# A square root of one identity column at the end of ScalarE's program in each of eight stages

## The diff under test

After its last copy or activation of a stage, ScalarE takes the square root of one column of the identity matrix and writes it to one column of the scratch tile that otherwise holds the stage's roots. Nothing reads the result: the next stage writes the whole scratch tile anew. The same two lines go into all six stage functions, and so into all eight stages; a semaphore is counted up that nobody waits for.

```diff
         take_roots, take_rstd = rstd_steps(c, "a_", double=False)
+        root_ready = sem("root_ready")
         block = ctx.enter_context(nc.Block())
...
             copy_pt(c["batches"] - 1, NH - 1)
             copy_out(c["batches"] - 1, NG - 1)
+            nc.scalar.activation(c["tmp"][:, 1, 0:1], c["ident"][:, 0:1], ACT.Sqrt).then_inc(root_ready, 1)
...
                 pair_of_units(pair)
             pair_of_units(blocks // 2 - 1)
             copy_x(blocks - 1, 1)
+            nc.scalar.activation(c["tmp"][:, 1, 0:1], c["ident"][:, 0:1], ACT.Sqrt).then_inc(root_ready, 1)
```

## The computation

```python
x = L0_attn_a_x
x = x + attn_bias(_layernorm(x))        # stage 1, softmax attention with a bias
x = x + experts(_layernorm(x))          # stage 2, top-1 experts, gelu, a layer norm inside
x = x + linear_attn(_layernorm(x))      # stage 3, relu features, no softmax
x = x + experts(_layernorm(x))          # stage 4
x = x + attn_relative(_layernorm(x))    # stage 5, softmax attention, relative positions
x = x + gated_experts(_layernorm(x))    # stage 6, silu, softmax gate, top 2
x = x + causal_attn(_layernorm(x))      # stage 7, softmax attention, causal
x = x + gated_experts(_layernorm(x))    # stage 8

def _layernorm(x, axis=-1, eps=1e-05):
    m = jnp.mean(x, axis=axis, keepdims=True)
    v = jnp.var(x, axis=axis, keepdims=True)
    return (x - m) / jnp.sqrt(v + eps)
```

## The kernel as it stood

| what | value |
|---|---|
| time, median of 3 (lowest to highest) | 4081.55 us (4080.99 to 4086.42) |
| profiled execution: its time, its span | 4081.46 us, 4079.6 us |
| granted TensorE clock over the span | 0.974 |
| PE busy | 3740.0 us (92%) |
| DVE busy | 2783.5 us (68%) |
| ACT busy | 2337.3 us (57%) |
| table loads put down to L126 | 7, for 8 stages |
| starts of stages 2, 3, 5, 6, 7, 8 | 714.7, 842.8, 1316.9, 2473.3, 2732.6, 3841.0 us |

### Its profile

The page is one execution under the profiler, slowest core; times in us unless marked ns, Lnnn a source line. Parts: engine busy times, 40 slices in busy tenths (PEclk is TensorE's granted clock), DMA queues, the critical chain, the costliest instruction groups (busy, mean ns, idle before and its releaser), DMA issues. The chain is left out here.

```text
span 4079.6 us, 106969 instructions
## 1 busy us (share of the span) xinstructions
PE 3740.0 (92%) x33596; PEld 2803.0 (69%) x33612; DVE 2783.5 (68%) x10173; ACT 2337.3 (57%) x6378; POOL 1238.6 (30%) x1651
## 2 busy tenths in 40 slices
PE   4999998879978799999999998879999999999898
PEld 3666666667766688888888884437777777777554
DVE  6999998668867455555555556875666666666498
ACT  4999998422223455555555553226666676766422
POOL 2222221333322433333333321103333333333310
PEclk9999999999989899999999998989999999999899
DMA  5444443000000212222222210000000000000000
GB/s 109 40 39 39 39 39 29 3 9 0 0 4 6 24 24 23 23 23 23 23 23 23 23 16 9 0 22 2 2 1 1 1 1 1 1 1 1 10 21 21
DMA packets 130590, 71.71 MB, mean 18 GB/s; under 512 B 10512, under 2 KB 128688, under 8 KB 129840
## 3 DMA queue, kind: packets, MB, share of 16 engines
q1 hardware_dynamic: 130352, 69.29, 13.5%
HBM read 14.74 MB, written 4.19 MB: 5 GB/s over the span
## 5 line engine op out<-in xcount | busy, mean ns | idle before, releaser
L706 POOL TENSOR_SCALAR c_prob<-c_prob,c_share 128x128 f32<-128x128 f32 (+1 forms) x1024 | 424.3, 425 | 732.8 <-DVE c_share L834 731.2
L2126 ACT ACTIVATE r_prob<-banks,r_nmax 128x256 f32<-128x256 f32 x1024 | 405.4, 477 | 404.7 <-DVE r_nmax L2215 354.6
L2215 DVE TENSOR_REDUCE r_nmax<-banks 128x2 f32<-128x512 f32 x512 | 329.9, 686 | 412.2 <-PE banks L2347 412.2
L2339 PE MATMUL banks<-r_kt,r_spread 128*128 128x256 f32 x2048 | 487.6, 381 | 14.4 <-DMA r_stack<-r_parts 14.4
L391 ACT ACTIVATE a_prob<-a_sc,a_nmax 128x256 f32<-128x256 f32 x1024 | 449.8, 505 | 45.6 <-DVE a_nmax L466 42.2
L749 ACT ACTIVATE c_prob<-c_sc,c_nmax 128x128 f32<-128x128 f32 (+1 forms) x1024 | 452.5, 449 | 32.1 <-issue 30.6
L466 DVE CUSTOM_DVE_ANT_0 a_sc<-banks,a_bias 128x256 f32<-128x256 f32 x1024 | 386.4, 417 | 65.6 <-PE banks L569 53.6
L2339 PEld LDWEIGHTS banks<-r_kt,r_spread 128*128 128x128 f32 x2048 | 371.3, 191 | 55.5 <-issue 15.1
L824 DVE CUSTOM_DVE_ANT_0 c_sc<-banks,c_mask 128x128 f32<-128x128 f32 (+1 forms) x1024 | 303.2, 352 | 142.0 <-issue 53.7
L579 PE MATMUL banks<-ident,a_prob 128*128 128x128 f32 x2048 | 315.3, 277 | 28.3 <-ACT a_pt L400 17.4
L1280 DVE SCALAR_TENSOR_TENSOR g_fresh<-banks,g_weight,g_fresh 128x128 f32<-128x128 f32 x1024 | 289.3, 342 | 11.3 <-PE banks L1112 7.4
(11 more groups left out here) (287 smaller groups left out, 7840.4 us busy)
## 6 DMA issues: line engine op xcount, KB each, us to landing
a_stack<-a_parts SPq DMA_DIRECT2D x384, 64.0 KB
r_stack<-r_parts SPq DMA_DIRECT2D x384, 64.0 KB
x_stream<-in_x SPq DMA_DIRECT2D x8, 512.0 KB, 7.2
a_bias<-in_a_bias SPq DMA_DIRECT2D x4, 1024.0 KB, 8.7
out<-x_stream SPq DMA_DIRECT2D x16, 256.0 KB, 2.3
g_w<-in_g_w SPq DMA_DIRECT2D x2, 512.0 KB, 3.7
f_w<-in_f_w SPq DMA_DIRECT2D x4, 128.0 KB
g_w_in<-in_g_in SPq DMA_DIRECT2D x2, 256.0 KB, 2.4
```

The lines of the kernel that those rows point to most:

```text
L706: ins = nc.gpsimd.tensor_scalar(prob[:, at, span], prob[:, at, span], 0.0, share[:, at, t:t + 1], ALU.add, ALU.mult)
L2126: ins = nc.scalar.activation(prob[:, s % 4, i, :], ps_s[:, s % 4, i * SEQ:(i + 1) * SEQ], ACT.Exp, bias=nmax[:, s % 4, i:i + 1], scale=-1.0)
L2215: nc.vector.tensor_reduce(nmax[:, s % 4, :], ps_s[:, s % 4].rearrange("p (i k) -> p i k", i=2), AX.X, ALU.min).then_inc(m_done, 1)
L2339: nc.tensor.matmul(ps_s[:, s % 4, i * SEQ:(i + 1) * SEQ], spread[:, u, q0:q0 + UQ].rearrange("p q h t -> p (q h t)"), kt[:, u, :], start=i ...
```

## Forecast, written ahead of the run

Stage hand-overs were taken as set by the last of DVE's 1/sqrt chain, weights' DMAs and GpSimd presets. Gains of 0.6 and 0.1 less 0.5 gave 0.2 us off 4081.55, or 4081.3; predicted 4081.5 us, range 4078.5 to 4086.5.

## Measured

Run time stayed within half a per cent, down by 0.28%.

| | before | after |
|---|---|---|
| time, median (lowest to highest), 7 runs each on one chip | 4081.24 us (4080.62 to 4086.42) | 4069.97 us (4065.89 to 4076.09) |
| ratio, 95% interval | | 0.9972 (0.9961 to 0.9984) |
| span of the profiled execution | 4079.6 us | 4068.1 us |
| mean granted TensorE clock | 0.974 | 0.973 |
| table loads put down to L126 | 7 | 1 |

What follows compares the result with a forecast made beforehand.

Steps and rivals of the forecast that it cites:

- 0.6 us gained at the start of stage 5: Start of stage 5: DVE's wait for the root shrinks, its chain comes 0.7 us earlier, presets catch it; 0.6 us gained.
- 0.1 at those of stages 6 and 8: Starts of stages 6 and 8: taken to be held by their weights too, so only 0.1 us gained.
- 0.5 lost at the end of stage 6: End of stage 6: ScalarE's load and root last to 2732.05, past DVE's end at 2731.55; hand-over 0.5 us later.
- at most about 3.7 us: All ten DVE waits for the root, 7.0 us together: at most about 3.7 us can go, most not on the path.
- The chain: DVE's steps for 1/sqrt at stage 5's start: 0.7 us earlier, then caught by GpSimd presets again.
- stages 6, 7 and 8 start held by their loads: Starts of these stages: TensorE waits for weights, in stage 7 until 8.5 us in; earlier roots bring nothing there.
- The slower way that the prediction named: Work shifted by a fraction of a microsecond meets the clock throttle otherwise: 10 us lost, 4092 us; chance of slower 0.03.

## Afterwards

### Why the prediction missed: right about the table, and the gain was elsewhere

The prediction was a sum of hand-overs between stages: 0.6 us gained at the start of stage 5, 0.1 at those of stages 6 and 8, 0.5 lost at the end of stage 6, together 0.2 us and no change that can be measured, 4081.5 us with a range from 4078.5 to 4086.5. The kernel took 4069.97 us against 4081.24.

*The main cause of the outcome.* The change puts six ScalarE instructions ahead of the loop of stage 7, and that gives 8.28 of the 11.5 us between the two profiled executions. Before, the loop lay so across a border of ScalarE's instruction stream, the end of one fetched piece, that its instructions were fetched anew in each pass: 146 packets of instructions in stage 7 instead of 81, and at 13 jumps back a wait of 2.35 us behind the jump and one of 1.2 us a few instructions later, 46.3 us in all. TensorE's wait for ScalarE's copy c_ot, 17.6 us, became one of 10.6 us for VectorE, and stage 7 fell from 1108.32 to 1100.04 us. With plain copies in the same eight places, which move no table load, the kernel took 4069.97 us where the kernel before took 4076.86 beside it; with six copies at the end of stage 5 alone 4070.53. With six copies behind the loop the packets stayed at 146 and the stage at 1106.63 us. In all, stage 7 took 1099.10 to 1100.04 us in the three kernels with six instructions more ahead of it, and 1106.63 to 1115.32 us in the five with none to three. The packets and the places of the waits are measured; that a border's place makes them is concluded from how the second wait moved, one row for each instruction added.

*What is left.* The 81 packets are still 5 for each pass and a rest, and VectorE stands still for 55.0 us in the same stage in the same two places of a pass, as it did before the change (53.7 us). TensorE's 10.6 us of waiting for VectorE come right behind these waits; whether moving VectorE's loop would free them was not tried.

*The step that failed* is the premise of the sum, that an added instruction costs its own time and what hangs on its semaphore, and nothing else. The sum had no term for where the instructions behind it come to lie. Such a term was there to be read in the kernel before, on its page:

```profile
L749 ACT ACTIVATE c_prob<-c_sc,c_nmax 128x128 f32<-128x128 f32 (+1 forms) x1024 | 452.5, 449 | 32.1 <-issue 30.6
```

30.6 us of idle time with no releaser, which the list of waits puts 13 times at the first instruction behind a loop's jump, is not a wait for data. That the change would end it could not be read from the trace, since that depends on how far the border is away; that it might could. The same move can go the other way: with three copies instead of six the stage took 1115.32 us in one run, 7.0 us more than before.

The Trainium skill, page "Runtime: NRT & Kernel Launch", section "Instruction fetch mechanics", says that each engine holds a window of two pages of instructions, and that a taken branch whose target is outside it stalls until the target's page is fetched. The trace agrees with it: ScalarE waited 2.51 us behind the first jump back, and 5 packets of instructions in queue 14 go with each jump. How large the window is, no run here shows. The page's sentence that crossing a page's border is mostly hidden is not borne out at this place, right behind a jump: the second wait of the same pass, 1.17 us, stands at the border itself.

*The terms that were forecast.* VectorE's (DVE's) waits for the root fell from 7.0 to 3.3 us; "at most about 3.7 us" was forecast. At the start of stage 5, 0.6 us was forecast and 0.76 measured: TensorE's first matmul came 6.49 us after the stage's start instead of 7.25, and at 7.26 with plain copies in place of the roots, which leave the load there. The start of stage 5 after the change:

```profile
1317.47 0.60 DVE L133 RECIPROCAL rstd<-norm_tmp 128x72 f32<-128x72 f32 x1 [0.33 <-ACT norm_tmp L126]
...
1318.64 0.76 DVE L139 TENSOR_SCALAR norm_tmp<-norm_tmp 128x72 f32<-128x72 f32 x1
1319.30 3.55 POOL L2073 MEMSET r_stack<- 128x4096 bf16 x1
...
1319.71 3.29 DVE L207 TENSOR_SCALAR r_xh<-x_stream,moments,rstd 128x128 f32<-128x128 f32 x2
```

The chain comes earlier and is caught again, as was said: L139 fell from 3.52 to 0.76 us, and L207 (0.60 us before) is stretched to 3.29 us instead, until GpSimd's preset of r_stack has ended. At the end of the stage the 0.76 us can't be found: stage 5 as a whole took 1155.29 us with the loads moved and 1155.27 with the copies, which move none. That stages 6, 7 and 8 start held by their loads held true as well: the first matmuls came 5.81, 8.65 and 5.87 us after their stage's start instead of 5.73, 8.57 and 6.09. At the end of stage 6 0.5 us of loss was forecast; the rows after the change:

```profile
2730.16 0.63 ACT L1181 ACTIVATE x_stream<-g_fresh 128x512 f32<-128x512 f32 x1 [12.14 <-DVEq L1347]
2730.81 1.28 ACT L1211 ACT_TABLE_LOAD   x1
2732.10 0.20 ACT L1211 ACTIVATE norm_tmp<-ident 128x1 f32<-128x1 f32 x1
2733.17 0.33 SPq L699 DMA_DIRECT2D c_wq<-in_c_wq  x1
```

From the end of ScalarE's copy (2730.79) to stage 7's first DMA it took 2.38 us, before 2.13 (2730.51 to 2732.64): 0.25 us lost, half of the forecast, as the next stage began 0.87 us behind ScalarE's end and not 1.09 as behind DVE's. So two terms of the sum were mis-sized, 0.5 us for 0.25 and 0.6 for 0.76; at the places where they arise the table's part is about half a microsecond (0.76 less 0.25), against the 0.2 of the sum, and whether it reaches the end of the kernel isn't shown. Square roots in stages 5 and 7 alone, with the loop moved by one instruction only, gave a ratio of 0.9997 (0.9988 to 1.0007).

*The other 3.2 us* of the 11.5 between the two profiled executions are the remaining stages, mostly 8 (-3.75 us) and 6 (+1.96). With the plain copies, in a later series beside the kernel before, the whole gain was 6.9 us and with six copies at the end of stage 5 6.3 us, so how much beyond stage 7 belongs to the change is open. Stage 8 in two stretches of 4 us before, 16 and 20 us after its start:

```profile
3856.96:3860.96 4.00, 4.00 (x8) 2.02 (x9) 0.64 (x3) 0.00 (x0) 0.47 (x1) 0.50 0.00 0
3860.96:3864.96 4.00, 4.00 (x17) 3.08 (x16) 1.91 (x6) 3.51 (x5) 2.08 (x2) 0.72 0.00 0
```

and after the change, 8 and 12 us after it:

```profile
3841.21:3845.21 4.00, 4.00 (x11) 2.56 (x11) 0.19 (x1) 0.92 (x1) 1.15 (x2) 0.50 0.00 0
3845.21:3849.21 4.00, 3.26 (x17) 2.12 (x16) 1.32 (x4) 1.09 (x2) 2.08 (x2) 0.96 0.00 0
```

TensorE had been idle for nearly 9 us at the hand-over (8.90 before, 8.69 after) and stood at half its clock (0.50, the level of 1.2 GHz). Before, it came back to 2.4 GHz some 22 us after the stage's start, after the change some 12 us; ScalarE's first copy of x came at 37.7 and at 33.9 us, and the 3.8 us between them are the stage's whole gain. In stage 6 it went the other way, 34.5 and 37.4 us. Stage 8 was also short (235.34 us) with six copies behind stage 7's loop, a kernel with all its fetches and all its loads in place, so it comes without either of the change's two effects. Whether it goes by the place of stage 8's own instructions was not settled: it was long in the kernel before and with 1, 2 and 3 instructions more ahead of it (238.2 to 238.6 us) and short with 6 and more (234.7 to 235.3 us), one profile each. The slower way that the prediction named, the clock met at another moment, exists, and in stage 8 it gave time back.

### What to carry to other kernels

When idle time is put down to issue, comes once for each pass of a loop and stands right behind the jump back, look at the packets of instructions over that stage: the loop may be fetched anew in each pass. Do so for every engine: here VectorE kept such waits after ScalarE had lost its own. A few instructions more or less ahead of such a loop can then be worth more than what they do, here from 8 us faster to 7 us slower (the latter in one run), so a change in an engine's program is to be tested against a kernel that has as many idle instructions in the same places. And compare stage by stage, since times of one kernel over 19 runs spread by 13 us here while the stage without ScalarE's waits stayed within 1 us in three kernels.

### What was unexpected in the hardware

The borders of the instruction stream can be seen to one instruction: with 0, 1 and 3 instructions added ahead of the loop, the second wait of each pass stood at its fifth, fourth and second row of work. The same 65 extra packets cost 46 us of waiting or 53, by where the border fell. The second wait ended 2.1 to 2.2 us after the first in the mean of the 13 passes, wherever it stood (2.19 us with the border at the fifth row, 2.09 at the fourth, 2.11 at the second). With the border at the second row only one exponential of 0.40 us lies in between and 1.7 us are waited, at the fourth and fifth rows three or four instructions of 0.9 to 1.0 us together and 1.2 us are waited: the sooner the border comes behind the jump, the less work hides the fetch. A table load started 0.02 us behind the copy before it (2730.79 to 2730.81), and the root behind the load 0.01 us after its end.
